# First weights in pieces, filler matmuls, x blocks stored one by one, and an own order for the first two pairs

### What is the reference?

```python
# x: (32, 64, 512), ctx: (32, 64, 512); 32 heads of 128 in 8 groups of 4 heads
q = (layernorm(x) @ Wq + bq)                      # 2048 tokens x 4096
k_, v_ = split(ctx @ Wkv + bkv, 2, axis=-1)       # 2048 tokens x 1024 each
scores = einsum('blkgd,bmkd->bkglm', q, k) * scale
attn = softmax(scores, axis=-1)
x = x + einsum('bkglm,bmkd->blkgd', attn, v).reshape(B, L, 4096) @ Wo + bo
# then a routed mixture of 8 low-rank experts on layernorm(x), added to x
```

### Which lines change?

The first weights are loaded in four transfers behind context tile 0 and ahead of tiles 1 to 3, each with its semaphore. Five matmuls of the unit matrix stand before the first transpose and five behind it. Each `x_dram` store is its own step, issued before one of the key products of steps 1 and 3, instead of seven in a row. The first query weights are loaded from ScalarE's queue, at the first key product of the last step, and are split after the fourth store. Duos 0 and 1 have an order of their own (`opening`) on every engine, in which products of duo 1 start between the scores of duo 0 and the last part of duo 1's order is drawn apart; the general `duo` loses its special branches.

```diff
-    order = [("c", 0), ("c", 1), ("c", 2), ("c", 3)]
+    order = [("c", 0), ("w",), ("c", 1)]
...
-            if chunk == 0 and t < 4:
+            if j == 0 and t < PTILES - 2:
+                order.append(("c", t + 2))
+            if j > 0 and chunk == 0 and t < 4:
...
-            for t in range(4):
+            load_c(0)
+            for c in range(KC):
+                sp.dma_start(raw[:, c, :], wkv_v[:, c, NKV * HD:NKV * HD + D]).then_inc(first_loaded[c], 16)
+            for t in range(1, 4):
                 load_c(t)
-            values_weights(0)
...
-                load_keys(g, 2 * p + 1, 2 * d + 1)
+                if not first:
+                    load_keys(g, 2 * p + 1, 2 * d + 1)
...
+                if first:
+                    sp.wait_ge(resid_ready, TILES)
+                    load_values(g, 2 * p, 2 * d)
+                    load_keys(g, 2 * p + 1, 2 * d + 1)
...
-                for op in range(OPS):
-                    act.dma_start(x_dram[duo, op], xo[:, op].rearrange("p s k n -> p (s k n)").bitcast(F32)).then_inc(blocks_stored, 16)
+                act.dma_start(x_dram[duo, op], xo[:, op].rearrange("p s k n -> p (s k n)").bitcast(F32)).then_inc(blocks_stored, 16)
...
-                elif name[0] == "K" and name[2:] == (0, 0):
-                    act.wait_ge(ring_filled, n)
-                    if name[1] + 1 < STEPS:
-                        split_wv(name[1] + 1)
-                    if name[1] == 1:
-                        store_blocks(1, 4)
-            split_q(0, list(USE_OF), True)
-            store_blocks(0, 8)
-            duo(0, 0, True)
-            duo(0, 1, False)
+                elif name[0] == "K":
+                    step, i = name[1], name[2] * KVH + name[3]
+                    if i == 0:
+                        act.wait_ge(ring_filled, n)
+                        if step + 1 < STEPS:
+                            split_wv(step + 1)
+                        else:
+                            act.wait_ge(wo_low, STEPS * KC)
+                            act.dma_start(raw[:], wq_v[:, :, 0:D]).then_inc(w_loaded, 16)
+                    if step in (1, STEPS - 1) and i < OPS:
+                        act.wait_ge(ring_filled, n)
+                        store_block(1 if step == 1 else 0, i, 4 if step == 1 else 8)
+                    if step == STEPS - 1 and i == 3:
+                        split_q(0, list(USE_OF), True)
+            opening()
...
-                if name == ("K", STEPS - 1, 0, 3):
+                if name == ("K", STEPS - 1, 0, 2):
                     for what in (1, 2, 3, 4):
                         combine_w(0, what, True)
...
+                    if name == ("V", 0, 0) and c == KC // 2:
+                        turn_tile(("c", 1))
...
+            def warm(times):
+
+                for _ in range(times):
+                    mm(ring[:, RING - 1, 0:P], ident[:], ident[:], start=True, stop=True)
...
+            def opening():
+
...
+                product(0, 0, 3, 0)
+                scores(0, 0, 0)
+                product(0, 0, 3, 1)
+                product(0, 1, 1, 0)
+                scores(0, 0, 1)
+                product(0, 1, 1, 1)
+                product(0, 1, 6, 0)
+                product(0, 1, 6, 1)
+                product(0, 1, 2, 0)
+                product(0, 1, 2, 1)
+                product(0, 1, 7, 0)
+                product(0, 1, 7, 1)
+                scores(0, 1, 0)
+                product(0, 1, 4, 0)
+                outputs(0, 0)
+                product(0, 1, 4, 1)
+                product(0, 1, 5, 0)
+                product(0, 1, 5, 1)
+                scores(0, 1, 1)
+                product(0, 1, 3, 0)
+                outputs(0, 1)
+                product(0, 1, 3, 1)
...
```

More of the change, by code:

```diff
@@ L616, in residual, with duo @@
                 nc.gpsimd.tensor_tensor(y[:, t, :], y[:, t, :], bo_bc, ALU.add).then_inc(resid_ready, 1)
-            def duo(g, p, first):
+            def opening():
+                residual(3)
+                residual(7)
+                keys_low(0)
+                query_low(0, "c11", 0)
+                query_low(0, "c11", 1)
+                query_low(0, "c21", 0)
+                query_low(0, "c21", 1)
+                split_wo(STEPS, [0])
+                values_low(0)
+                query_low(0, "c22", 0)
+                split_wo(STEPS, [1])
+                query_low(0, "c12", 0)
+                query_low(0, "c22", 1)
+                shift(0, 0)
+                query_low(0, "c12", 1)
+                keys_low(1)
+                shift(0, 1)
+                normalise(0, 0)
+                probs_low(0, 0)
+                split_wo(STEPS, [2])
+                query_low(1, "c11", 0)
+                normalise(0, 1)
+                query_low(1, "c11", 1)
+                probs_low(0, 1)
+                split_wo(STEPS, [3])
+                shift(1, 0)
+                keys_low(2)
+                query_low(1, "c21", 0)
+                query_low(1, "c21", 1)
+                shift(1, 1)
+                normalise(1, 0)
+                values_low(1)
+                probs_low(1, 0)
+                query_low(1, "c22", 0)
+                normalise(1, 1)
+                query_low(1, "c12", 0)
+                probs_low(1, 1)
+                query_low(1, "c22", 1)
+                query_low(1, "c12", 1)
+                shift(2, 0)
+                keys_low(3)
+                shift(2, 1)
+                split_q(1, [0], False)
+                normalise(2, 0)
+                split_q(1, [2], False)
+                probs_low(2, 0)
+                normalise(2, 1)
+                split_q(1, [1], False)
+                values_low(2)
+                probs_low(2, 1)
+                split_q(1, [3], False)
+                split_q(1, [5], False)
+                shift(3, 0)
+                split_q(1, [4], False)
+                split_q(1, [6], False)
+            def duo(g, p):
                 d = g * DUOS + p
@@ L624, in duo @@
                 keys_low(2 * d)
[L625 to L626 removed]
+                shift(2 * d - 1, 1)
                 query_low(d, "c11", 0)
@@ L826, in swap_sum, with opening @@
                 swap(other, row_sum, slice(c * D // QR, (c + 1) * D // QR)).then_inc(sum_swapped, 1)
-            def duo(g, p, first):
+            def opening():
+                for m in range(len(kv_order) - SLOTS, len(kv_order)):
+                    act.wait_ge(kv_stored[m % SLOTS], kv_value[m])
+                first_product(0, 0, 0)
+                first_product(0, 0, 1)
+                values_high(0)
+                query_high(0, "c11", 0)
+                keys_high(0)
+                split_wo(STEPS, [0])
+                query_high(0, "c11", 1)
+                query_high(0, "c21", 0)
+                query_high(0, "c21", 1)
+                query_high(0, "c22", 0)
+                copy_half(0, 0)
+                split_wo(STEPS, [1])
+                query_high(0, "c12", 0)
+                first_product(1, 1, 0)
+                query_high(0, "c22", 1)
+                copy_half(0, 1)
+                swap_max(0, 0)
+                query_high(0, "c12", 1)
+                first_product(1, 1, 1)
+                keys_high(1)
+                exponents(0, 0)
+                swap_max(0, 1)
+                swap_sum(0, 0)
+                exponents(0, 1)
+                split_wo(STEPS, [2])
+                query_high(1, "c11", 0)
+                act.wait_ge(blocks_stored, 16 * DUOS * OPS)
+                probs_high(0, 0)
+                copy_half(1, 0)
+                swap_sum(0, 1)
+                query_high(1, "c11", 1)
+                output_high(0, 0, 0)
+                output_high(0, 0, 1)
+                split_wo(STEPS, [3])
+                swap_max(1, 0)
+                probs_high(0, 1)
+                copy_half(1, 1)
+                keys_high(2)
+                query_high(1, "c21", 0)
+                query_high(1, "c21", 1)
+                exponents(1, 0)
+                output_high(0, 1, 0)
+                output_high(0, 1, 1)
+                swap_max(1, 1)
+                swap_sum(1, 0)
+                exponents(1, 1)
+                values_high(1)
+                query_high(1, "c22", 0)
+                query_high(1, "c12", 0)
+                probs_high(1, 0)
+                swap_sum(1, 1)
+                copy_half(2, 0)
+                output_high(1, 0, 0)
+                query_high(1, "c12", 1)
+                query_high(1, "c22", 1)
+                output_high(1, 0, 1)
+                probs_high(1, 1)
+                copy_half(2, 1)
+                swap_max(2, 0)
+                split_q(1, [0], False)
+                keys_high(3)
+                output_high(1, 1, 0)
+                swap_max(2, 1)
+                exponents(2, 0)
+                split_q(1, [2], False)
+                output_high(1, 1, 1)
+                swap_sum(2, 0)
+                exponents(2, 1)
+                swap_sum(2, 1)
+                probs_high(2, 0)
```

(211 more changed lines are left out.)

234 lines of the change are left out of this document (100 added, 134 removed).

### What did one profiled run look like?

The page is one execution under the profiler, slowest core; times in us unless marked ns, Lnnn a source line. Parts: engine busy times, 40 slices in busy tenths (PEclk is TensorE's granted clock), DMA queues, the critical chain, the costliest instruction groups (busy, mean ns, idle before and its releaser), DMA issues.

```text
span 1085.7 us, 17254 instructions
## 1 busy us (share of the span) xinstructions
PE 1044.4 (96%) x5389; PEld 856.2 (79%) x5389; DVE 804.9 (74%) x1420; ACT 556.7 (51%) x1314; POOL 675.2 (62%) x563
## 2 busy tenths in 40 slices
PE   7999999887999999999999999999999999999996
PEld 6887787665788888888888888888888888887884
DVE  4463346346887797788878877987888797878986
ACT  3122113126665565667566656756675666565420
POOL 1275126746787677578767867875786678675300
PEclk9999999889899999999999999999999999999998
DMA  8647863775645546282646546382736456350013
GB/s 307 198 122 260 278 201 96 285 267 208 214 156 200 205 149 254 98 322 94 255 145 212 199 158 239 108 291 98 287 112 245 141 207 238 121 156 11 1 39 117
DMA packets 85608, 197.98 MB, mean 182 GB/s; under 512 B 10512, under 2 KB 43320, under 8 KB 70336
## 3 DMA queue, kind: packets, MB, share of 16 engines
q1 hardware_dynamic: 83552, 182.78, 48.5%
q10 hardware_dynamic: 2016, 14.68, 3.3%
HBM read 161.78 MB, written 35.65 MB: 182 GB/s over the span
## 4 chain that ended last, share of the span: by engine, by line
PE 84%; DVE 6%; DMA 4%; ACT 2%; POOL 2%; issue 1%; SPq 1%; ACTq 1%; DVEq 0%
PE banks L1432 25%; PE banks L1433 24%; PE banks L1434 23%; PE banks L1565 5%; PE banks L1549 3%; PE banks L1548 3%; PE banks L1457 2%; DMA raw<-in_L_xattn_Wkv_dram 1%; DMA k_raw<-keys_dram 1%; DMA keys_dram<-parts 1%; ACTq L765 1%; SPq L388 1%; DMA raw<-in_L_xattn_Wq_dram 1%; POOL wo_l L545 0%; DVE xo L984 0%
## 5 line engine op out<-in xcount | busy, mean ns | idle before, releaser
L1432 PE MATMUL banks<-wo_h,xo 128*128 128x512 f32 x512 | 203.9, 398 | 0.0
L545 POOL TENSOR_TENSOR qT_l<-parts,qT_h 128x512 fp32r<-128x512 f32 x128 | 165.3, 1297 | 60.0 <-ACT qT_h L717 59.9
L1433 PE MATMUL banks<-wo_l,xo 128*128 128x512 f32 x512 | 200.0, 391 | 0.0
L1434 PE MATMUL banks<-wo_h,xo 128*128 128x512 f32 x512 | 199.5, 390 | 0.0
L1432 PE MATMUL banks<-xo,w_h 128*128 128x512 f32 x448 | 183.0, 408 | 10.2 <-DVE parts L1023 5.0
L1433 PE MATMUL banks<-xo,w_h 128*128 128x512 f32 x448 | 178.9, 399 | 0.0
L1434 PE MATMUL banks<-xo,w_l 128*128 128x512 f32 x448 | 177.6, 396 | 0.0
L545 POOL TENSOR_TENSOR xo<-sT,xo 128x512 fp32r<-128x512 f32 (+1 forms) x72 | 102.1, 1418 | 76.9 <-ACT xo L717 76.9
L984 DVE TENSOR_TENSOR xo<-banks,xo 128x512 fp32r<-128x512 f32 (+1 forms) x156 | 100.8, 665 | 25.9 <-ACT xo L717 25.4
L1132 DVE SCALAR_TENSOR_TENSOR parts<-banks,g_bias,parts 128x512 f32<-128x512 f32 x128 | 94.8, 742 | 31.6 <-PE banks L1434 29.1
L1432 PEld LDWEIGHTS banks<-wo_h,xo 128*128 128x128 f32 x512 | 96.1, 188 | 23.2
(11 more groups left out here) (142 smaller groups left out, 2271.0 us busy)
## 6 DMA issues: line engine op xcount, KB each, us to landing
xo<-x_dram SPq DMA_DIRECT2D x105, 1024.0 KB, 5.0
x_dram<-xo ACTq DMA_DIRECT2D x14, 1024.0 KB, 11.1
raw<-in_L_xattn_Wkv_dram SPq DMA_DIRECT2D x8, 1024.0 KB, 6.3
values_dram<-parts SPq DMA_DIRECT2D x64, 128.0 KB, 2.5
keys_dram<-parts SPq DMA_DIRECT2D x32, 256.0 KB, 3.5
raw<-in_L_xattn_Wq_dram SPq DMA_DIRECT2D x8, 1024.0 KB, 5.7
k_raw<-keys_dram SPq DMA_DIRECT2D x32, 256.0 KB, 3.6
raw<-in_L_xattn_Wo_dram SPq DMA_DIRECT2D x8, 1024.0 KB, 7.9
```

Of the source, the lines that this page charges most:

```text
L545: return nc.gpsimd.tensor_tensor(dst, src, high_part.bitcast(F32), ALU.subtract)
L1432: mm(dst, stat[0], mov[0], start=start, stop=False)
L1433: mm(dst, stat[0], mov[1], start=False, stop=False)
L1434: return mm(dst, stat[1], mov[0], start=False, stop=stop)
```

### How long did it take before?

| what | before |
|---|---|
| device time, median of 3 | 1088.46 us |
| device time of the profiled execution | 1087.98 us |
| span of the profiled execution | 1085.7 us |
| TensorE (PE) busy | 1044.4 us, 96% |
| VectorE, ScalarE, GpSimd busy | 804.9, 556.7, 675.2 us |
| the chain that ended last: TensorE, VectorE, DMA | 84%, 6%, 4% |
| PE busy from 300 to 900 us | 600.00 us |
| one 128x512 matmul, mean | 390 to 408 ns |
| x_dram<-xo stores | 14 of 1024 KB, median 11.1 us to land |

### What was expected?

TensorE is busy throughout the loop over pairs, so only its idle or half-clock time before 300 us could be saved: 5 + 2 + 8 + 5 = 20 us, giving 1068.5 us, range 1060 to 1077.

### Did it help?

Change in run time: -0.28%.

The changed kernel took 1085.09 us (median of 22 executions) against 1088.50 us (22 executions): a ratio of 0.9972, 95% interval 0.9965 to 0.9979. So it is faster by 3.4 us, where 20 were forecast. One of the 22 executions of the changed kernel took 3599.59 us and is left out of the ratio. The profiled execution took 1085.55 us, its span is 1083.3 us.

A forecast was written before the change was run, and what follows sets the result against it.

The forecast's parts named there:

- the new start: At the start: earlier weights begin the first product about 3.5 us sooner, unit-matrix matmuls return part of 2.4 us; 5 us.
- The seven stores of the second step: Around 100 us: seven stores in a row cost TensorE 2.0 us idle and some clock; spreading returns about 2 us.
- The stop ahead of the first pair: Between 200 and 230 us: storing x blocks sooner lets key stores through earlier, saving 8 of 12.8 us.
- the two later waits: Counted within 200 to 230 us, where TensorE is idle 8.6 us and some 21 half-speed matmuls add 4 us.
- the two late terms: Sooner stores before the pairs, 8 of 12.8 us; second-pair products between first-pair scores, 230 to 300 us, 5 of some 14.
- one way to the other side: Late part: stores collide with key products, new pair order stalls TensorE; 10 us gain lost, 15 more, near 1093; slower 0.03.

### Why was the prediction wrong?

**The main cause** of so small a gain is the new start: 5 us were forecast to be saved, and 4.0 were lost by the end of the first step, which is 9.0 of the 16.5 us missing at the loop's begin. The saving was counted because the first product begins sooner and at full clock. Both happened (7.08 us instead of 10.45; matmuls of 0.39 us instead of 0.63), and after four value products TensorE was 3.9 us ahead. But the same edit turns each context tile of the first step only two products ahead of its use, where four were turned ahead before. Between those tiles, ScalarE's list holds the split of the key weights, for which it waits 5.53 us, and VectorE's holds two rounds of layer-norm statistics. TensorE runs out of tiles twice, for 3.19 and for 1.54 us, with matmuls of 0.63 us behind the first stop (granted clock 0.50 from 27 to 29 us), and ends the first step at 64.2 us instead of 60.2. With the tiles turned three ahead and nothing else changed, the step ended at 58.6 us and the kernel took 1078.78 us instead of 1085.09: 6.3 us, nearly twice the whole measured gain. With the start put back to that of before, but for the weights in four pieces, it took 1082.23 us, so the new start as written costs about 2.9 us. The step that failed was to count the start's gain at its first matmul and to take it as kept, without asking how many tiles remain in hand behind it. How much of the 3.9 us is due to the matmuls of the unit matrix, and how much to the earlier weights, is not shown: no kernel left out the one alone.

The Trainium skill, "TensorE: Matmul & The Clock Gate", section "Architectural detail: the array is 16× 32×32, not 1× 128×128", calls the queues of ScalarE and VectorE strict FIFOs. The trace agrees: the next tile's high part began at 24.04 us, right behind the split, though that needed nothing of it.

**The seven stores of the second step** were forecast to bring 2 us if spread. They brought 3.6 us there: with the stores in a row alone put back the second step ended at 115.3 us, with them spread at 111.7. In a row, their issue kept ScalarE from the next high parts until 108.8 us, and TensorE stood 2.13 us; spread, it did not stand. But this gain was taken back behind 130 us: ScalarE waits there for the weights of the third step's keys, with two tiles behind it. They land when the queues have moved the blocks: ScalarE begins their split at 131.20 us with the stores spread, at 130.38 us in a row, and at 127.10 us in the kernel before, each time 29.5 or 29.6 us after the first store was issued. In the kernel before, the stores began about 4 us sooner because its first step ended 4 us sooner. TensorE arrived early and stood 4.18 us. With the split moved behind the last tiles, on top of three tiles ahead, another 2.6 us came off (1076.13 us). The forecast missed that the queues are full from 100 to 130 us (DMA share 0.94 in the kernel before, 0.98 in the changed one), so that TensorE's time won there is only won if it has work that needs no load; the third step lost 5.4 us. The Trainium skill, "DMA: Bandwidth & Descriptors", section "Issuing engines are not separate DMA queues", says that transfers issued by different engines run on the same 16 DMA engines and interleave. The trace agrees: the 1 MB load from SyncE's queue took 12.9 us beside ScalarE's stores, where the median of such loads was 6.2 us.

**The stop ahead of the first pair** was to shrink by 8 us of 12.8, because stores begin sooner. It did not shrink: TensorE waited 6.82 us instead of 5.01 for the bank that a key store held up. The blocks were complete only at about 200 us, since the kernel was then 5.7 us late, and seven stores again met the last key stores. Behind that point, the first pairs need 85.5 us instead of 96.5 (from the first query product to the loop): the two later waits of 2.38 and 1.20 us with their half-clock matmuls, which the forecast had booked ahead of the pairs, are gone. The new order alone does not remove them: with the stores in a row put back, a wait of 2.63 us stands at the same place (226.36 us). Together the two late terms, 13 us in the forecast, came to 9.2 us (11.0 less 1.8). The new order could have brought more: at 261.37 us TensorE waits 5.37 us for a block of x that SyncE requests at 253.68 us only, behind loads of keys and values in its list. That is read from the trace and was not tried.

The sum, then: 5 + 2 + 13 = 20 us were forecast. At the same points the profiles show 4.0 us lost by the end of the first step, 3.7 won in the second, 5.4 lost in the third, and 9.2 won from the last key product to the loop: 3.5 us. Against the forecast that is 9.0 us less from the start, 5.4 less in the third step, for which nothing was counted, 3.8 less at the end, and 1.7 more from the second step. The forecast had named one way to the other side, stores colliding with the key stores; it held in kind, at 1.8 us, and was not the main cause.

### What carries over to other kernels?

When a start is sped up by loading something sooner, count for every in-order engine what stands between two tiles that TensorE needs, and keep more tiles in hand than the longest of those waits lasts, with the work behind it; a lead of two value products (3.2 us each) did not cover a wait of 5.5 us, the split of 2.2 us behind it and the next tile's own high and low parts (0.6 and 0.7 us); a lead of three nearly did. Time won while the DMA queues are full is handed back at the next wait for a load unless the instructions behind that wait are moved ahead of it. After a change at the start, compare the two traces at fixed points of the program before looking at its end.

### What was not expected of the hardware?

With ten matmuls of the unit matrix (as the trace counts them) in front of the first transpose and ten behind it, the first product ran at the upper clock level, with 0.39 us a matmul from 7.39 us on; in the kernel before, the first eleven took 0.63 us or more. That the unit matrix did it was not tried by itself. And the time of the same 1 MB weight load depends on its company: 6.2 us in the median, 11.1 us in the first microseconds (issued 10.80, used at 21.95), 12.9 us beside the block stores. Issuing it sooner did not help there: in the kernel before, the first of these loads was issued 1.3 us later (12.14 us) and had landed by 20.23 us.
